# A recurrence with 14 warm-up steps, a token stage in another order, and two pieces of values on VectorE

### Which function is being tuned?

```python
# x: [2, 2048, 256]; H, DH, E, SEL = 8, 64, 5, 2
# attention part: a recurrent layer
xi = einsum('btd,hd->bth', layernorm(x), Wi) + bi
h_new = tanh(xt + h @ Wh.T + bh)             # scan over t, h0 = 0
x = x + hs
# second part, on layernorm(x)
q, k = x @ Wq, x @ Wk                        # 8 heads of 64
gl_v = x @ Ws                                # [b, t, 8, 5]
wv = topk_mask(gl_v, 2) * sigmoid(gl_v)
xv = einsum('btd,edk->btek', x, Wv)          # 5 expert values per token
v = einsum('bthe,btek->bhtk', wv, xv)        # each head mixes them
probs = softmax((q * 64 ** -0.5) @ k.T)
attn = probs @ v
mask_o = topk_mask(x @ Wd, 2)
out = einsum('bthe,bthk,ekd->btd', mask_o, attn, Wo)
x = x + out
```

### What was edited?

Three things. The warm-up has 14 steps instead of 16, so 18 main steps compute their inputs and 14 get them copied. In the token stage the products of a pair of rows run four pairs behind its transposes, the maxima, the comparisons and the mixing of values stand at other places in the order, and the stores of rows come ahead of the stores of values. Of the eight pieces of values of the first pair of heads, the sixth and the last (5 and 7) are made by VectorE in unit 0, at steps 0 and 2 and at steps 8 and 10; GpSimd makes 0 to 3 ahead of unit 0 and 4 and 6 in it.

```diff
-WARM = 16
+WARM = 14
+COLD = L - WARM
-MAXIMA_BESIDE = [(0,), (1,), (2,), (3,), (4,), (5,), (6,), (7,), (8,), (9, 10), (11, 12, 13)]
+LAG = 4
+BY_VECTOR = {0: 5, 8: 7}
+MAXIMA_BESIDE = {5: (0, 1), 6: (2,), 7: (3,), 9: (4, 5), 10: (6,), 11: (7,), 13: (8, 9), 14: (10,), 15: (11,),
+                 16: (12, 13), 17: (14, 15), 18: (16,), 19: (17,)}
+COMPARED_AFTER = {3: 0, 5: 1, 7: 2, 9: 3, 11: 4, 15: 5}
...
 # SyncE
                 load_weights(1)
+                store_rows1(2)
+                store_rows1(3)
+                sp.wait_ge(back, L)
                 for j in range(JT):
-                    if j in (1, 3):
-                        store_rows1(2 + j // 2)
-                    if j == 5:
-                        sp.wait_ge(back, L)
...
 # GpSimd
-                for n, ts in enumerate(((0, 1), (), (2,), (3,), (4,), (5,), ())):
+                for n, ts in enumerate(((), (0,), (1,), (2,), (3,), (), ())):
                     count_ranks(n)
...
                     if u == 0:
-                        if j >= 8:
-                            values(4 + j // 4, j % 4)
+                        if j < 8:
+                            values(4 + j // 4 * 2, j % 4)
...
 # VectorE
+                def values(t, part):
+                    m = mixed_o[:].rearrange("p j h e d -> p (j h) e d")
+                    to = v_sb[0][:, 2 * t:2 * t + 2].rearrange("p j h d -> p (j h) d")
+                    if part == 0:
+                        eng.wait_ge(xv_in[t % 3], 16 * (t // 3 + 1))
+                        eng.wait_ge(gates_ready, next(i for i, (lo, hi) in enumerate(ROUTED) if 2 * t + 1 < hi) + 1)
+                        for j in range(2):
+                            counted(v.tensor_tensor(mixed_o[:, j], xv_c[t % 3][:, j].unsqueeze(1).to_broadcast([P, 2, E, DH]),
+                                                    gates[:, 0, 2 * t + j, 0:2, :].unsqueeze(3).to_broadcast([P, 2, E, DH]),
+                                                    ALU.mult))
+                    else:
+                        eng.wait_ge(dve, count[0])
+                        link(v.tensor_tensor(m[:, :, 0:4:2, :], m[:, :, 0:4:2, :], m[:, :, 1:4:2, :], ALU.add))
+                        link(v.tensor_tensor(to, m[:, :, 0, :], m[:, :, 2, :], ALU.add))
+                        eng.wait_ge(v_ready, t)
+                        v.tensor_tensor(to, to, m[:, :, 4, :], ALU.add).then_inc(v_ready, 1)
...
-                add_row(16)
+                for s in range(L - COLD, 17):
+                    add_row(s)
...
-                compare(0)
                 for m in range(UNIT + EARLY):
-                    if m in (2, 4, 6, 8):
-                        compare(m // 2)
-                    elif m == 11:
-                        compare(5)
                     maximum(m)
-                    if m in (0, 2, 4, 6, 8):
-                        sigmoids(m // 2)
-                    elif m == 11:
-                        sigmoids(5)
-                    if m in (2, 4, 6, 8):
-                        choose(m // 2 - 1)
-                    elif m == 11:
-                        choose(4)
+                    if m in COMPARED_AFTER:
+                        n = COMPARED_AFTER[m]
+                        compare(n)
+                        sigmoids(n)
+                        if n:
+                            choose(n - 1)
...
+                    if g // (2 * BLOCK) * 2 * BLOCK in BY_VECTOR:
+                        values(BY_VECTOR[g // (2 * BLOCK) * 2 * BLOCK], g // BLOCK % 2)
...
 # TensorE
-                for j in range(JT):
-                    rows = list(range(AT_ONCE + 4 * j, min(AT_ONCE + 4 * j + 4, L)))
-                    pe.wait_ge(norm2, 2 * j + 2)
-                    if j >= 2:
-                        pe.wait_ge(tp2_out, DC * (j - 1))
-                    transpose_pair(j, j, x_sb, tk, tp2)
-                    for s in rows[0:2]:
-                        back_to_rows(s)
...
+                for j in range(JT + LAG):
+                    if j < JT:
+                        rows = list(range(AT_ONCE + 4 * j, min(AT_ONCE + 4 * j + 4, L)))
+                        pe.wait_ge(norm2, 2 * j + 2)
+                        if j >= 2:
+                            pe.wait_ge(tp2_out, DC * (j - 1))
+                        transpose_pair(j, j, x_sb, tk, tp2)
+                        for s in rows:
+                            back_to_rows(s)
+                    if j and j % 4 == 0 and j < JT:
                         project(("k", 0, j // 4 - 1))
                         project(("q", 0, j // 4 - 1))
+                    elif j == JT:
+                        project(FIRST[-1])
+                    for b in range(B if j >= LAG else 0):
+                        token_products(B * (j - LAG) + b)
+                        for m in MAXIMA_BESIDE.get(j, ())[b:b + 1]:
+                            maximum(m)
```

More of the change, by code:

```diff
@@ L739, in _ @@
                 start_states(WARM)
-                seed_inputs(WARM, WARM + WARM)
-                for s in range(WARM, L):
+                seed_inputs(COLD, WARM + COLD)
+                for s in range(COLD, L):
                     if s < L - 1:
                         seed_inputs(s + 1, WARM + s + 1)
-                    add_row(s - WARM)
+                    add_row(s - COLD)
                 eng.wait_ge(h_ready, 2 * (WARM + L))
@@ L1032, in _ @@
                     for n in (0, 1) if w == 0 else (w + 1,):
-                        if n == 2 * GJ:
+                        if n == 2 * GJ - (COLD - WARM) // 2:
                             pe.wait_ge(tp1_act, 2 * GJ)
@@ L1036, in _ @@
                             x_part(n % 3, L - WARM + n, first=(n == 0), kept=True)
-                    if w == 6:
+                    if w == 2 * GJ - (COLD - WARM) // 2 - 2:
                         transposes1(GJ, 2 * GJ)
@@ L1043, in _ @@
                 pe.wait_ge(started, DC)
-                with pe.Fori(0, WARM // 2 - 1) as i:
+                with pe.Fori(0, COLD // 2 - 1) as i:
                     h_part(0, i * 2 + WARM, i * 2)
@@ L1048, in _ @@
                     x_part(0, i * 2 + 2)
[L1049 to L1053, removed]
+                h_part(0, L - 2, COLD - 2)
+                x_part(1, COLD - 1)
+                h_part(1, L - 1, COLD - 1)
+                for s in range(COLD, L):
+                    pe.wait_ge(seeded, s - COLD + 1)
                     h_part(s % 2, WARM + s, s)
-                    back_to_rows(s - WARM)
-                back_to_rows(16)
+                    back_to_rows(s - COLD)
+                back_to_rows(WARM)
                 pe.wait_ge(mismatch, 1)
                 nc.tensor.transpose(tk[0][0:1, 0:P], worst[:], ident[:]).then_inc(worst_turned, 1)
-                for s in range(17, AT_ONCE):
+                for s in range(WARM + 1, AT_ONCE):
                     back_to_rows(s)
@@ L1069, in _ @@
                             h_part(s % 2, r * L + (WARM + L + s), s)
-                            if s < WARM - 1:
+                            if s < COLD - 1:
                                 x_part((s + 1) % 2, s + 1)
                             elif s < L - 1:
-                                pe.wait_ge(seeded, r * WARM + (WARM + s + 2 - WARM))
+                                pe.wait_ge(seeded, r * WARM + (WARM + s + 2 - COLD))
                     pe.wait_ge(h_ready, 2 * (WARM + C * L))
@@ L1091, in token_products @@
                     last.then_inc(tok, 1)
-                for j in range(JT):
-                    rows = list(range(AT_ONCE + 4 * j, min(AT_ONCE + 4 * j + 4, L)))
-                    pe.wait_ge(norm2, 2 * j + 2)
-                    if j >= 2:
-                        pe.wait_ge(tp2_out, DC * (j - 1))
-                    transpose_pair(j, j, x_sb, tk, tp2)
-                    for s in rows[0:2]:
-                        back_to_rows(s)
-                    if j and j % 4 == 0:
+                for j in range(JT + LAG):
[8 more added lines that the diff above has]
+                    if j and j % 4 == 0 and j < JT:
                         project(("k", 0, j // 4 - 1))
                         project(("q", 0, j // 4 - 1))
[L1104 to L1113, removed]
-                            maximum(m)
[L1115 to L1122, removed]
+                    elif j == JT:
[3 more added lines that the diff above has]
+                        for m in MAXIMA_BESIDE.get(j, ())[b:b + 1]:
+                            maximum(m)
                 pe.wait_ge(ident_copied, 1)
@@ L1281, in _ @@
                             keep_inputs(n)
-                    if w == 5:
+                    if w == 2 * GJ - (COLD - WARM) // 2 - 3:
                         for n in range(GJ, 2 * GJ):
@@ L1313, in _ @@
                     normalise(s)
[L1314 to L1320, removed]
+                for j in range(JT + LAG):
+                    if j < JT:
+                        act.wait_ge(tp2, j + 1)
+                        for k in range(DC):
```

(11 more changed lines are left out.)

### Where does the old version spend its time?

One profiled execution on the slowest core, in us unless ns is written; L12 is line 12 of the kernel. 1 busy time (PEld: TensorE's weight loads), 2 busy tenths in 40 slices (PEclk: granted clock), 3 DMA queues, 4 the chain that ended last, 5 costly groups with the idle time before them and its releaser, 6 DMA issues.

```text
span 1587.2 us, 23365 instructions
## 1 busy us (share of the span) xinstructions
PE 1511.8 (95%) x7505; PEld 628.9 (40%) x7505; DVE 1070.7 (67%) x1417; ACT 1237.8 (78%) x1583; POOL 1314.5 (83%) x1201
## 2 busy tenths in 40 slices
PE   6979779999999999999999999999999999999997
PEld 6965333333333333333333333333333333333433
DVE  7155568777777777777777766666676677777532
ACT  3436538888888888888888888888888888888883
POOL 1025867889999999999999998888988989998766
PEclk9999979999999999999999999999999999999999
DMA  3007221011011101001111122111121101100112
GB/s 137 1 6 192 70 63 30 11 30 31 22 46 31 31 23 34 24 28 31 37 47 48 47 69 53 52 52 54 48 53 49 29 21 30 31 14 15 34 41 60
DMA packets 79689, 68.41 MB, mean 43 GB/s; under 512 B 34833, under 2 KB 74833, under 8 KB 79057
## 3 DMA queue, kind: packets, MB, share of 16 engines
q1 hardware_dynamic: 79568, 66.94, 14.9%
HBM read 50.55 MB, written 16.37 MB: 42 GB/s over the span
## 4 chain that ended last, share of the span: by engine, by line
PE 69%; ACT 10%; issue 4%; DVE 2%; POOL 1%; ACTq 0%; DVEq 0%
PE av L917 27%; PE s_ps L905 19%; ACT probs L1190 9%; PE mx_ps L884 8%; PE s_ps L868 7%; PE s_ps L971 2%; PE s_ps L925 2%; PE s_ps L931 2%; PE s_ps L957 1%; PE mx_ps L971 1%; DVE tops L644 1%; DVE sum_ps L672 1%; POOL sum_hi L585 1%; ACT s_ps L1218 0%; POOL mixed_o L559 0%
## 5 line engine op out<-in xcount | busy, mean ns | idle before, releaser
L644 DVE TENSOR_REDUCE tops<-mx_ps 128x2 f32<-128x1024 f32 x512 | 625.1, 1221 | 324.6 <-PE mx_ps L884 322.0
L585 POOL TENSOR_TENSOR sum_hi<-sum_hi,probs 128x512 f32<-128x512 f32 x448 | 572.8, 1278 | 104.4 <-ACT probs L1190 91.6
L1190 ACT ACTIVATE probs<-s_ps 128x1024 f32<-128x1024 f32 x512 | 497.4, 1022 | 162.6 <-PE s_ps L905 104.6
L1218 ACT ACTIVATE s_ps<-shift_t 128x1024 f32<-128x1024 f32 x510 | 515.2, 1024 | 44.9 <-DVE y L693 21.0
L905 PE MATMUL s_ps<-q_s,k_s 64*128 64x512 f32 x2048 | 491.2, 598 | 2.7 <-ACT s_ps L1218 2.3
L917 PE MATMUL av<-probs,v_sb 128*64 128x512 f32 x2048 | 490.9, 600 | 0.0
L884 PE MATMUL mx_ps<-k_hi,q_hi 64*128 64x512 f32 x1024 | 294.8, 572 | 19.8 <-DVE tops L644 18.6
L672 DVE TENSOR_TENSOR sum_ps<-probs,sum_ps 128x512 f32<-128x512 f32 x416 | 287.3, 691 | 35.5 <-ACT probs L1190 16.1
L905 PEld LDWEIGHTS s_ps<-q_s,k_s 64*128 64x128 f32 x2048 | 179.8, 185 | 158.8 <-ACT s_ps L1218 112.7
L917 PEld LDWEIGHTS av<-probs,v_sb 128*64 128x64 f32 x2048 | 132.7, 136 | 250.1 <-issue 232.7
L884 PEld LDWEIGHTS mx_ps<-k_hi,q_hi 64*128 64x128 f32 x1024 | 96.1, 184 | 339.9 <-DVE tops L644 230.1
(11 more groups left out here) (133 smaller groups left out, 1165.4 us busy)
## 6 DMA issues: line engine op xcount, KB each, us to landing
xv_c<-xv_dram SPq DMA_DIRECT2D x64, 320.0 KB, 3.1
shift_t<-shift_dram SPq DMA_DIRECT2D x29, 512.0 KB, 5.5
xv_dram<-tok_sb SPq DMA_DIRECT2D x32, 160.0 KB, 1.8
x_sb<-x SPq DMA_DIRECT2D x4, 1024.0 KB, 8.0
x_dram<-xn SPq DMA_DIRECT2D x8, 512.0 KB, 6.5
x<-x_dram SPq DMA_DIRECT2D x32, 128.0 KB, 2.4
out<-y SPq DMA_DIRECT2D x64, 64.0 KB, 2.3
acc_dram<-acc SPq DMA_DIRECT2D x4, 640.0 KB, 3.5
```

The lines of the kernel that those rows point to most:

```text
L585: e.tensor_tensor(a, a0, x, ALU.add).then_inc(hi_added, 1)
L644: v.tensor_reduce(tops[:, u % 2, i, c, :], mx_ps[:], AX.X, ALU.max).then_inc(mx_free, 1)
L1190: a(probs[g % PBUF][:], s_pair[pair_of(g)][:], ACT.Exp, scale=SCALE).then_inc(exp_done, 2)
L1218: a(s_pair[pair_of(g)][:], shift_t[u % 2][:].bitcast(F32), ACT.Copy).then_inc(seed_in, 1)
```

### How long did it take before?

| | |
|---|---|
| time, median of 3 runs | 1588.06 us (1586.19 to 1588.36) |
| time of the profiled execution | 1589.12 us |
| its span in the trace | 1587.2 us |
| mean granted clock of TensorE | 0.988 |
| TensorE busy | 1511.8 us (95%) |
| VectorE busy | 1070.7 us (67%) |
| ScalarE busy | 1237.8 us (78%) |
| GpSimd busy | 1314.5 us (83%) |

### Faster or slower?

New time over old: 0.9943, so faster.

| | before | after |
|---|---|---|
| time, median | 1587.20 us (4 runs, 1586.19 to 1588.36) | 1578.48 us (4 runs, 1575.86 to 1579.75) |
| ratio to before | | 0.9943, 95% interval 0.9929 to 0.9956 |
| the profiled execution's own time | 1589.12 us | 1578.77 us |
| its span | 1587.2 us | 1577.0 us |
| mean granted clock of TensorE | 0.988 | 0.994 |

The kernel became faster by 0.57%, 8.7 us by the medians. The three last lines cut the beginning into pieces: up to the first transpose 2.16 us are gained, in the token stage 7.03 (100.90 to 93.87 us), and in unit 0 0.90 are lost (44.82 to 45.72). Behind unit 1's shift the profiled execution has 1.91 us less than that of before (1320.07 against 1321.98).

The account below looks back on a forecast made before the run. The change acts in the first 275 us; behind that TensorE is the limit. Recurrence 2 us and token stage with clock 17 gained, unit 0 4 lost: 1588 - 2 - 17 + 4 = 1573 us, range 1565 to 1582.

Parts of the forecast that it names:

- Two warm-up steps fewer are worth 2 us net: Recurrence: 3.6 us saved, less some 0.2 us for each of two computed inputs and about 0.7 us per waiting row.
- The token stage gives 15 us: Token stage: without the stops, TensorE's work of some 78 us alone bounds it; shift starts near 203, not 220.4.
- The last maxima, which had nothing beside them, save their time when placed beside tokens: Token stage's end: maxima come every 2.1 us; beside tokens they should let the shift start near 203.
- about 2 us from the clock in the first blocks: First blocks behind the token stage: about 2 us gained from the clock, beside the stage's 15 us.
- VectorE's two pieces of values cost 4 us in unit 0: Unit 0: VectorE, already ending waits of TensorE, gets two pieces and waits for GpSimd's piece 4; cost 4 us.
- a low price for VectorE: Unit 0: each of VectorE's two pieces takes some 3 us, judged by its 512-element additions of 0.69 us.
- a wait for GpSimd's piece: Unit 0: VectorE must also wait for GpSimd's piece 4, 4 us.
- the relief that the prediction granted it: Unit 0: GpSimd loses about 10 us of work, which it needs since its ranks start a few microseconds later.
- What the beginning gains reaches the end: Behind the first 275 us TensorE is the limit and stays busy, so the gain should arrive almost whole.
- A repeat of the recurrence after 14 steps: Recurrence: difference over tolerance brings 63 rounds of 32 steps, about 4,800 us in all; chance 3 in 100.

### Why was the prediction right in its direction, and which of its steps were not?

The main cause of the measured gain (1587.2 to 1578.5 us) is one order on GpSimd. Before, it mixed two pieces of values ahead of its second count of ranks, VectorE waited 11 us in order for that count, and TensorE stopped for 8 us behind it. With only this order put back into the changed kernel, VectorE waited 13.1 us, TensorE stopped for 7.6 us, and the kernel took 1586.6 us, 0.9994 of before. No run makes this change alone in the kernel of before: that the gain needs the order is shown, not that the order would give it without the products that run four pairs behind and the other moves. The prediction forecast 1573 us with a range of 1565 to 1582, a gain of 15 us of which 8.7 came. The sum owes some of its nearness to luck: the token stage gave 8 us less than forecast, while unit 0 lost 0.9 us and not the 2 that its terms make (4 lost, 2 back from the clock), and the kernel behind unit 0 gave 1.9 us that no term held. Its steps, measured in the profiled executions, which lie 10.2 us apart:

- **Two warm-up steps fewer are worth 2 us net: right, term by term.** From the second warm-up step to the last main step it took 84.10 us instead of 87.22 (3.6 us saved, less two steps that take 1.79 and not 1.56 us), and the flag came 4.26 us behind that step instead of 2.93, as two more rows wait ahead of it. The first transpose of the token stage came 2.16 us earlier. With 16 steps put back, the way from the second warm-up step to that transpose took 95.58 us against 93.51 (95.66 before).
- **The token stage gives 15 us, because TensorE's work alone bounds it and the shift starts near 203: this is the step that failed.** The stage gave 7.0 us; the shift started at 211.2. The stop of 8 us and the bare maxima went as described, but the sum put nothing in their place. VectorE still had to compare, make sigmoids and choose, some 5 us in a row between two maxima, for which TensorE has one buffer; that made four stops of 6.95 us together. Behind two of them the matmuls ran at the lower level of the clock, some 3.3 us more (3.32 instead of 1.94, 3.03 instead of 1.61, and two smaller ones). With only the sigmoids and the choice moved one maximum later, the clock stayed at 1.00 there, the stage was 4.5 us shorter and the kernel took 1574.9 us. The matmuls of the stage took 84.2 to 84.5 us in three traces with the old row of gate work (the changed kernel, 16 steps, no pieces on VectorE) and 80.9 in both with the row broken up. So somewhat over half of the missing 8 us is shown to be VectorE's order; 5.4 us of shorter stops remained in that kernel, and no run took those away.
- **The last maxima, which had nothing beside them, save their time when placed beside tokens: right only by way of the clock.** With the last four bare again (and the sixth comparison ahead of them) the stage was 1.1 us longer, since beside the tokens they were waited for as well. What they cost came behind: the clock stood at 0.50 as unit 0 began, and unit 0 took 2.6 us more. The prediction's "about 2 us from the clock in the first blocks" was that.
- **VectorE's two pieces of values cost 4 us in unit 0: right in size, partly by luck.** With all pieces on GpSimd, unit 0 took 41.5 us instead of 45.7 and the kernel 1575.2 us. The 4 us were reached by a low price for VectorE and a wait for GpSimd's piece: the pieces took 5.8 and 4.4 us (3.69 + 1.31 + 0.42 + 0.42, and 2.88 + 0.68 + 0.42 + 0.43) and not 3 each, while the wait did not come. What TensorE paid was waits for maxima behind VectorE's mixing, the longest of 1.71 us, and matmuls at the lower clock behind that one. The clock alone is not the cost: with 16 warm-up steps it stayed at 1.00 in unit 0, behind the same wait of 1.70 us, and unit 0 still took 45.2 us, with more waits for maxima in place of slow matmuls. GpSimd did not need the relief that the prediction granted it: with all pieces on it, TensorE never waited for it there.
- **What the beginning gains reaches the end: right.** The 8.3 us at unit 1's shift are there at the end, with 1.9 us more in the profiled execution. All seven traces of changed kernels have 1320.0 to 1320.9 us from unit 1's shift to the end of the span, against 1322.0 before; where that comes from no run isolates.
- **A repeat of the recurrence after 14 steps: did not happen.**

The two costs, VectorE's gate work in one row and its pieces in unit 0, are separate: with the sigmoids and the choice moved and the values on GpSimd at once, the kernel took 1569.6 us, 0.9887 of before. Of the change's three parts, two gained and the third gave 4 us back.

### What carries over to other kernels?

When a stop of the bounding engine goes away, do not count down to that engine's bare work: list what the in-order engine behind the stop still has to do between two items that the bounding engine waits for, and look for the next stop behind the longest row of it. Work moved to relieve an engine pays only if that engine ends a wait there; GpSimd, busy as it was, ended none of TensorE's in unit 0, before or after, and VectorE did. And a loose stretch (short matmuls with waits between them) is priced by the clock of the stretch behind it, not only by its own waits.

### What did the runs show of the hardware?

VectorE's and GpSimd's instructions took longer here where they ran side by side. In the run that moved the sigmoids and the choice one maximum later, the two multiplications of VectorE's second piece take this long (its timeline), most of it with GpSimd idle:

```profile
240.50 1.85 DVE L706 TENSOR_TENSOR mixed_o<-xv_c,gates 128x640 f32<-128x640 f32 x2
```

In the changed kernel the same two of the first piece take 3.69 us, beside GpSimd's multiplication at 216.76 and its addition at 219.32, and that addition takes 1.73 us against 1.28 at 233.19. The Trainium skill, "SBUF — State Buffer", section "Who interferes with whom", says that a VectorE instruction with two inputs in SBUF contends with a GpSimd instruction that reads SBUF; the traces agree, with 3.69 against 1.85 us.

The time of the first matmuls differs between executions: sixteen of them took 2.02 us in the run with 16 warm-up steps and 3.76 in that of the changed kernel, although the first transposes ahead of them start at 13.62 us in both. The profile's granted clock is 1.00 in both from 18 to 22 us, so what slowed them stays open. The second warm-up step starts between 21.56 and 24.29 us in the eight traces; absolute starts in them have to be compared from a common event.

Nor does the clock fall behind the same stop each time. Behind the stop of 2.11 us at 184.59 in the changed kernel it was 0.72 (184 to 190 us); behind one of the same length at 184.66 in the run with 16 warm-up steps it stayed at 1.00 (184 to 190 us), and fell behind the next stop, of 2.58 us, to 0.57 (194 to 202 us).
